# Expert rows turned in 32x32 blocks and carried across partitions by DMA, in place of matrix-engine transposes

### What is the reference?

```python
xn = _layernorm(x)                                  # x: (2, 2048, 256)
# attention: qkv = silu(xn @ w_qkv), scan over blocks with a decayed state,
#            rms norm, sigmoid gate, output projection
...
_, topk_idx = jax.lax.top_k(logits + router_bias, K)            # K = 4 of E = 64
comb = jnp.zeros((n, E)).at[jnp.arange(n)[:, None], topk_idx].set(topk_scores)
g = jax.nn.silu(jnp.einsum('nd,edf->nef', flat, wg))            # d = 256, f = 64
u = jnp.einsum('nd,edf->nef', flat, wu)
routed = jnp.einsum('ne,nef,efd->nd', comb, g * u, wd)
...
x = x + attention(xn) + routed + shared
```

### Which lines change?

The rows of a pair are turned by one DVE transpose, which turns each 32x32 block in its place (`xz`). POOL then stores `xz` to DRAM with one DMA, waits for it to land, and loads it back with four DMAs, one for each group of 32 partitions, so that the blocks land on the right partitions of `xsT`, which now has two buffers. DVE turns the two pairs of the next slot in each slot, and the rows are loaded by SP two pairs earlier. PE's transposes and ACT's copies of them are gone; `gate_up` reads `xsT` in 4 runs of 32 elements per tile half. The expert slots begin one slot later (slot 27 in place of 26).

```diff
-EXPERT0 = ROUTE0 + 3 * NSB + 1
+EXPERT0 = ROUTE0 + 3 * NSB + 2
...
+TB = 32
+BLK = P // TB
...
+    xz_dram = nc.dram_tensor("rows_turned", [2, P, BLK, 4 * TB], F32, kind="Internal").ap()
...
-        xsT = keep("xsT", [P, 2, KD, P])
...
+            xz = sb("xz", [P, BLK, 2 * KD, TB])
+            xsT = [sb(f"xsT{i}", [P, BLK, 2 * KD, TB]) for i in range(2)]
...
+        xz_back = xz_dram.rearrange("s (a i) b m -> s b i a m", i=TB)
...
             def load_rows(q):
-                sp.dma_start(xs[q % 2][:], slot_x_pair[q]).then_inc(pair_loaded[q % 2], 16)
+                if q >= NPAIR:
+                    return
+                if q >= 2:
+                    sp.wait_ge(xz_ready, q - 1)
+                sp.dma_start(xs[q % 2][:], slot_x_pair[q]).then_inc(pair_rows_loaded[q % 2], 16)
...
+            for q in range(2, 4):
+                load_rows(q)
             for s in range(EXPERT0, EXPERT1):
                 for q in range(2 * (s - EXPERT0), 2 * (s - EXPERT0) + 2):
+                    load_rows(q + 4)
                     sp.wait_ge(y_mm, q + 1)
                     if q + 2 < NPAIR:
-                        load_rows(q + 2)
                         load_experts(q + 2)
...
+            for q in range(NPAIR):
+                pool.wait_ge(xz_ready, q + 1)
+                pool.wait_ge(xsT_loaded[q % 2], 16 * BLK * (q // 2))
+                pool.dma_start(xz_dram[q % 2], xz[:].rearrange("p b k j -> p b (k j)")).then_inc(xz_stored, 16)
+                pool.wait_ge(xz_stored, 16 * (q + 1))
+                if q >= 2:
+                    pool.wait_ge(gu_mm, q - 1)
+                for b in range(BLK):
+                    pool.dma_start(xsT[q % 2][b * TB:(b + 1) * TB, :, :, :].rearrange("p a k j -> p a (k j)"),
+                                   xz_back[q % 2, b]).then_inc(xsT_loaded[q % 2], 16)
...
-            def turned(q):
-                act.wait_ge(xsT_mm, q + 1)
-                act.copy(xsT[:].rearrange("p j k m -> p (j k m)"), bank[6][:]).then_inc(xsT_ready, 1)
...
+            def turn_rows(q):
+                dve.wait_ge(pair_rows_loaded[q % 2], 16 * (q // 2 + 1))
+                dve.wait_ge(xz_stored, 16 * q)
+                dve.transpose(xz[:], xs[q % 2][:].rearrange("p t (k b i) -> p b (t k) i", b=BLK, i=TB)).then_inc(xz_ready, 1)
...
+                if EXPERT0 <= s + 1 < EXPERT1:
+                    turn_rows(q0 + 2)
                 if 0 < s:
                     routing(s)
...
                 if projects:
                     decay_keys(s)
+                if EXPERT0 <= s + 1 < EXPERT1:
+                    turn_rows(q0 + 3)
                 if delivers:
                     add_out(s - 2, 0)
...
-            def turn(q):
+            def gate_up(q):
                 pe.wait_ge(routed, 1)
-                pe.wait_ge(pair_loaded[q % 2], 80 * (q // 2 + 1))
+                pe.wait_ge(pair_loaded[q % 2], 64 * (q // 2 + 1))
+                pe.wait_ge(xsT_loaded[q % 2], 16 * BLK * (q // 2 + 1))
                 pe.wait_ge(ys_ready, q)
                 for j in range(2):
                     for k in range(KD):
-                        o = (j * KD + k) * P
-                        mm = pe.transpose(bank[6][:, o:o + P], xs[q % 2][:, j, k * P:(k + 1) * P], ident[:])
-                mm.then_inc(xsT_mm, 1)
-
-            def gate_up(q):
-                pe.wait_ge(xsT_ready, q + 1)
-                for j in range(2):
-                    for k in range(KD):
                         mm = pe.matmul(bank[7][:, j * P:(j + 1) * P], we[q % 2][:, j, k * P:(k + 1) * P],
-                                       xsT[:, j, k, :], start=(k == 0), stop=(k == KD - 1))
+                                       xsT[q % 2][:, :, j * KD + k, :], start=(k == 0), stop=(k == KD - 1))
```

More of the change, by code:

```diff
@@ L113, in lightning_moe @@
             lc = sb_in(st)("lc", [P, NT, E])
+        with ExitStack() as st:
+            sb = sb_in(st)
+            xz = sb("xz", [P, BLK, 2 * KD, TB])
+            xsT = [sb(f"xsT{i}", [P, BLK, 2 * KD, TB]) for i in range(2)]
         yk = [keep(f"yk{i}", [P, TOPK, D]) for i in range(2)]
@@ L267, in lightning_moe @@
         ssq_added = sem("ssq_added")
-        xsT_mm = sem("xsT_mm")
-        xsT_ready = sem("xsT_ready")
+        xz_ready = sem("xz_ready")
+        xz_stored = sem("xz_stored")
         gu_mm = sem("gu_mm")
@@ L284, in lightning_moe @@
         pair_loaded = many("pair_loaded", 2)
+        pair_rows_loaded = many("pair_rows_loaded", 2)
+        xsT_loaded = many("xsT_loaded", 2)
         y_stored = many("y_stored", 2)
@@ L636, in _ @@
                     silu_kv(s, 0)
-                if experts:
-                    turned(q0)
                 if projects:
@@ L655, in _ @@
                     silu_q(s)
-                if experts:
-                    turned(q0 + 1)
                 if attends:
@@ L1258, in _ @@
                     scores(s - 1)
-                if experts:
-                    turn(q0)
                 if s > FIRST_OUT + 2:
@@ L1278, in _ @@
                     project_q(s)
-                if experts:
-                    turn(q0 + 1)
                 if attends:
```

### What did one profiled run look like?

One profiled execution on the slowest core, in us unless ns is written; L12 is line 12 of the kernel. 1 busy time (PEld: TensorE's weight loads), 2 busy tenths in 40 slices (PEclk: granted clock), 3 DMA queues, 4 the chain that ended last, 5 costly groups with the idle time before them and its releaser, 6 DMA issues.

```text
span 1831.1 us, 34221 instructions
## 1 busy us (share of the span) xinstructions
PE 1793.9 (98%) x12597; PEld 1605.3 (88%) x12597; DVE 1169.4 (64%) x2367; ACT 760.4 (42%) x1427; POOL 320.6 (18%) x314
## 2 busy tenths in 40 slices
PE   6999999999999999999999999999999999999998
PEld 5888899999888888888888888889999999999997
DVE  7888777777454544544545445467777777765565
ACT  4333334333444544544445445443333333433331
POOL 2232345545000000000000000023232323200011
PEclk9999999999999999999999999999999999999998
DMA  6655422323344444444444444422121213200013
GB/s 220 220 207 213 141 90 81 108 66 102 98 138 123 122 138 123 121 137 123 136 124 123 139 120 123 139 85 81 59 87 53 90 58 94 72 31 1 1 58 104
DMA packets 174900, 199.00 MB, mean 109 GB/s; under 512 B 19600, under 2 KB 154256, under 8 KB 174736
## 3 DMA queue, kind: packets, MB, share of 16 engines
q1 hardware_dynamic: 150032, 138.09, 24.8%
q0 software_dynamic: 12288, 33.57, 5.7%
q10 hardware_dynamic: 12416, 25.17, 3.7%
HBM read 110.76 MB, written 86.00 MB: 107 GB/s over the span
## 4 chain that ended last, share of the span: by engine, by line
PE 93%; DVE 4%; issue 1%; ACT 1%; DMA 0%; SPq 0%; DVEq 0%; ACTq 0%
PE bank L1139 7%; PE bank L1119 7%; PE bank L1141 7%; PE bank L1140 7%; PE bank L1121 6%; PE bank L1120 6%; PE bank L1163 6%; PE bank L1180 6%; PE bank L1171 6%; PE bank L1183 6%; PE bank L1210 5%; PE bank L1218 3%; PE bank L1192 3%; PE bank L1194 3%; PE bank L1193 3%; PE bank L1156 3%
## 5 line engine op out<-in xcount | busy, mean ns | idle before, releaser
L1139 PE MATMUL bank<-wh,xh 128*128 128x256 f32 x1024 | 311.0, 304 | 0.0
L503 POOL DMA_INDIRECT yk<-slot_y,pos x128 | 125.8, 983 | 1011.4 <-DMA slot_y<-ys 748.8
L1141 PE MATMUL bank<-wh,xl 128*128 128x256 f32 x1024 | 288.8, 282 | 0.0
L1140 PE MATMUL bank<-wl,xh 128*128 128x256 f32 x1024 | 288.3, 282 | 0.0
L588 ACT ACTIVATE kv<-bank 128x512 f32<-128x512 f32 x256 | 152.9, 597 | 300.2 <-PE bank L1141 300.2
L940 DVE SCALAR_TENSOR_TENSOR state<-state,hc,bank 128x128 f32<-128x128 f32 x448 | 155.8, 348 | 86.6 <-PE bank L1171 73.1
L1139 PEld LDWEIGHTS bank<-wh,xh 128*128 128x128 f32 x1024 | 193.6, 189 | 15.9 <-issue 15.9
L1119 PE MATMUL bank<-xh,wh 128*128 128x512 f32 x512 | 207.2, 405 | 0.0
L1121 PE MATMUL bank<-xh,wl 128*128 128x512 f32 x512 | 202.4, 395 | 0.0
L1120 PE MATMUL bank<-xl,wh 128*128 128x512 f32 x512 | 202.0, 395 | 0.0
L1140 PEld LDWEIGHTS bank<-wl,xh 128*128 128x128 f32 x1024 | 193.8, 189 | 0.0
(11 more groups left out here) (162 smaller groups left out, 3600.2 us busy)
## 6 DMA issues: line engine op xcount, KB each, us to landing
slot_x<-zeros ACTq DMA_DIRECT2D x8, 3072.0 KB, 10.2
we<-wexp_in SPq DMA_DIRECT2D x192, 128.0 KB, 2.3
xs<-slot_x SPq DMA_DIRECT2D x96, 256.0 KB, 2.7
slot_y<-ys SPq DMA_DIRECT2D x96, 256.0 KB, 2.4
wd<-wdown_in SPq DMA_DIRECT2D x192, 64.0 KB, 2.2
raw<-wqkv_in SPq DMA_DIRECT2D x16, 384.0 KB, 3.7
xin<-x_rows SPq DMA_DIRECT2D x8, 512.0 KB, 4.4
xn_rows<-xn SPq DMA_DIRECT2D x8, 512.0 KB, 5.5
```

Of the source, the lines that this page charges most:

```text
L1139: pe.matmul(dst, lh, rh, start=(k == 0), stop=False)
L1140: pe.matmul(dst, lh, rl, start=False, stop=False)
L1141: mm = pe.matmul(dst, ll, rh, start=False, stop=(k == KD - 1))
```

### How long did it take before?

| | |
|---|---|
| median of 3 runs | 1833.52 us (1833.5 to 1834.05) |
| profiled execution, its own time | 1832.82 us |
| profiled execution, span of the trace | 1831.1 us |
| granted TensorE clock, mean | 0.997 of full speed |
| PE busy | 1793.9 us, 98% |
| PE weight loads busy | 1605.3 us, 88% |
| DVE busy | 1169.4 us, 64% |
| ACT busy | 760.4 us, 42% |
| POOL busy | 320.6 us, 18% |
| chain of waits that ended last | PE 93%, DVE 4%, issue 1%, ACT 1% |

### Faster or slower?

New time over old: 0.9768, so faster.

The changed kernel takes 1791.93 us (median of 4 runs) against 1833.51 us, a ratio of 0.9768 with a 95% interval of 0.9755 to 0.9781: 2.3% faster, about 42 us. The ratio leaves out one of the four runs, a slow one of 1935.46 us at a granted clock of 0.85; the other three took 1789.95 to 1792.17 us at 0.997 or 0.998. The profiled execution took 1791.69 us, its span is 1788.9 us.

The account below looks back on a forecast made before the run. The prediction took PE, without a break in the expert slots, as the bound: 1833.5 us less 48 us gives 1785.5 us, plus some 5 us for pipeline filling and late DVE passes, forecast 1791 us, between 1782 and 1852.

Parts of the forecast that it names:

- What bounds the kernel: In the expert slots PE works without a break, and its order of instructions sets the end.
- What PE gives back: Two transpose groups leave PE in each of 48 slots: 0.44 and 0.56 us, 1.0 us a slot, 48 us in all.
- The allowance of 5 us for filling the pipeline and for late DVE passes: Some 5 us added to the time for filling the pipeline and for DVE passes that come late.
- DVE has room: In expert slots half-idle DVE gains two transposes a slot, an estimated 0.7 us each, which should fit before its own waits.
- POOL keeps up: POOL's store, landing and four loads a pair, 2 x (2.8 + 4.0) = 13.6 us, just fit a slot of 14.3 us.
- The way to a slower kernel: Direct DMAs cost POOL as much as gathers, DVE waits for stores, slots grow to 15.6 us: 1849 us; chance of slower 0.30.

### Why the prediction held, and which of its terms did not

**The main cause.** The kernel became 42 us faster because PE, which all but never waits in the 48 slots with experts, has 96 groups of four transposes less, each worth 0.44 us: 96 x 0.44 = 42.2 us. Taking the transposes out with nothing in their place gave the same time within the noise (1790.2 us against 1791.9), and putting them back into the changed kernel, with all of the new path kept, brought it to 1834.4 us against 1833.6 before.

**What bounds the kernel: right.** The forecast had PE without a break in these slots and its order of instructions setting the end. PE was 98% busy before and after over the whole span, and busy for 500.0 of the 500 us from 600 to 1100 us, in the midst of these slots, in both kernels.

**What PE gives back: over-sized.** The forecast took the distance from a group's first weight load to the next work, 0.44 us for the first group of a slot and 0.56 us for the second, 1.0 us a slot and 48 us in all. The second holds 0.12 us that goes to whatever comes behind the 512-column projection of q. With the transposes gone, the first two loads of the attention take 0.34 us where the later pairs take 0.22 us. The term is 0.88 us a slot, 42 us. With the second group alone taken out the kernel was 22.6 us faster (19.6 to 25.7), and its stretch with experts 21.7 us shorter, where 0.56 us a slot would have given 26.9 us.

**The allowance of 5 us for filling the pipeline and for late DVE passes: right in total by luck.** Nothing of that size was lost, yet it made up for the 5.8 us by which the term above was too large (48 against 42.2). In the slots themselves the new path costs nothing: 683.2 us from the first gate product to the last, against 683.1 us with no path at all. Only the first filling shows. DVE's first transpose stands before the work on the attention's scores and waits for the rows that have just been scattered; its second waits for the first store to land; and PE waits for DVE in turn. DVE's timeline, and then PE's waits there, after; last, PE's wait before its first transposes in the kernel before:

```profile
479.67 0.71 DVE L992 STREAM_TRANSPOSE xz<-xs 128x512 f32<-128x512 f32 x1 [5.48 <-DMA xs<-slot_x]
...
483.99 0.71 DVE L992 STREAM_TRANSPOSE xz<-xs 128x512 f32<-128x512 f32 x1 [0.96 <-DMA rows_turned<-xz]
```

```profile
PE bank L1219 <- DVE acc L987: 2.7, 2, 2.1
PE bank L1207 <- DVE sm L944: 1.6, 2, 1.0
```

```profile
PE bank L1203 <- issue: 2.5, 1, 2.5
```

Of these 4.3 us the kernel before had 1.6 us too (1.0 and 0.6 us at the same two places), so 2.7 us are new, once; the 2.5 us before its first transposes are gone. The two about cancel.

**DVE has room: right.** An estimated 0.7 us a transpose was forecast, and 0.70 us was measured for 128x512 elements. The page "VectorE: DVE Perf Modes" of the Trainium skill (section "The three transpose paths") says that DVE turns 32x32 blocks only, and lists TensorE and a DMA path for a full 128x128 turn. The changed kernel is built to that: 96 DVE passes do the blocks, and 480 DMAs, five a pair, carry them to their partitions.

**POOL keeps up: right, with more room than was thought.** The forecast took 1.0 us for issuing a direct DMA, and 1.25 us, the cost of a gather, in the case in which the kernel gets slower. Measured are 0.55 us, so four loads take 2.18 us and not 4.0. The other term was too small: from the store to the loads 2.8 us were forecast, the landing alone, and the mean is 3.58 us where the landing ended the wait. A pair needs 5.8 us and a slot 11.5 of 14.4 us; forecast were 13.6 of 14.3. The two errors run against each other, and that of the loads is the larger.

**The way to a slower kernel: a real one, though not at a gather's price.** With each load issued twice the kernel took 1912.6 us, 79 us more than before the change, and DVE waited for POOL's store at 95 of 96 transposes. The slot grew to POOL's own cycle, 8.48 us for each of its two pairs, 17.0 us, as the forecast had it for a POOL that does not keep up. PE felt it through DVE, as forecast (38.3 us of waits on DVE's additions), and also directly, in 48.6 us of waits for the doubled loads.

The landing itself: by the Trainium skill ("DMA: Bandwidth & Descriptors", section "Anatomy of one DMA — SWDGE (gpsimd) path") a DMA of POOL takes about 2.0 us and its bytes at 436 GB/s. Estimated from that page, the store's 256 KB land after 2.6 us; the trace has 2.8 us as the median in the changed kernel, and 3.5 us with the loads doubled.

### What carries over to other kernels?

Where one engine is full, as PE here, work moved from it is worth the time it frees there, and that time is read between the starts of the neighbours and not from the durations of the instructions. Subtract what the work behind will pay in its place: look at how the same work stands behind other neighbours. For a path over other engines, set up the cycle of the slowest of them (issue, landing, loads) against the slot before building it, with means and not with one reading, since a cycle adds up by the mean. Here the path cost nothing in the slots while its two cycles took 11.5 us of a slot of 14.4 us, and with 17.0 us for the two it cost 121 us, almost three times what the change had gained.

### What did the runs show of the hardware?

- A direct DMA with 128 runs of 512 bytes or 2 KB (the runs as the kernel lays them out) occupied POOL for 0.55 to 0.56 us, an indirect one of 128 rows for 0.95 us with 0.31 us of gap behind it.
- Short weight loads right behind a 512-column matmul took 0.12 us more for the first group, whatever the group was: transposes 0.56 against 0.44 us, attention 0.34 against 0.22 us.
- From issuing a store of 256 KB on POOL to the loads behind it were 3.58 us in the mean where the landing ended the wait, but between 2.9 and 6.3 us in single cases.
- Products that read their moving operand in runs of 32 elements took 275 ns, as the contiguous ones did, and the stage took 683.2 us with them and 683.1 us without.
- With PE paused by waits (each load issued twice), the some 4860 matrix instructions of the stage were busy for 729 us in place of 692 us, at a mean granted clock of 0.98 in place of 1.00.
